# Diagonal blocks of the max pass as tasks of their own, in an attention layer with a feed-forward part

### What is the reference?

```python
mod = (_silu(c) @ wmod).reshape(8, 6, 1, -1)
sa, ca, ga, sb, cb, gb = ...                       # ga, gb are kept at least 0.25 away from 0
h = _layernorm(x) * (1 + ca) + sa
Q = ((h @ W_dq) @ W_uq), K = ((h @ W_dkv) @ W_uk), V = ((h @ W_dkv) @ W_uv)   # 16 heads of 16
scores = where(causal, Q K^T / 4, -inf)
x = x + ga * ((softmax(scores) @ V) @ W_o)
h = _layernorm(x) * (1 + cb) + sb
x = x + gb * ((h @ W1[b].T + b1[b]) @ W2[b].T + b2[b])                       # one W1, W2 per batch
```

### What was edited?

The diagonal block of 128 x 128 scores of each head is no longer part of a max tile. For each group and each block of queries a task `diag` computes the blocks of four heads into the scratch bank `sc`, ScalarE copies them to SBUF (`dg`, four buffers), GpSimd masks them in place, and VectorE reduces two such tasks with one instruction into `mxd`. The remaining max tiles are plain reductions over whole blocks to the left of the diagonal. The three partial maxima are merged into `mfin`. Diagonal tasks stand in the first eight of the twelve slots of the group before, ahead of the second score tile; other tasks move to other slots, GpSimd's work is ordered by slots, and the value blocks have 17 columns instead of 32.

```diff
-    for qb in range(T):
-        for k0 in range(0, (qb + 1) * P, NQ):
-            w = min(NQ, (qb + 1) * P - k0)
+    for qb in range(1, T):
+        for k0 in range(0, qb * P, NQ):
+            w = min(NQ, qb * P - k0)
             fit = min(GH, NQ // w)
             for h0 in range(0, GH, fit):
-                max_tiles.append((qb, h0, fit, k0, w, k0 + w == (qb + 1) * P))
+                max_tiles.append((qb, h0, fit, k0, w))
...
+    DIAG = [[("diag", g, qb) for qb in range(T)] for g in range(G + 1)]
     for g in range(1, G + 1):
-        place("pre" if g == G else "att", [g * NST - LEAD], [("max_t", g)])
+        kind = "pre" if g == G else "att"
+        place(kind, range((g - 1) * NST, (g - 1) * NST + T), DIAG[g])
+        place(kind, [g * NST - LEAD], [("max_t", g)])
...
-    place("pre", (26, 27, 28, 29), UPS[1])
-    place("post", (30, 31, 32, 34), LN2_T)
-    place("post", (35, 36, 37, 38), FFN)
+    place("pre", (32, 34, 35, 36), UPS[1])
+    place("post", (28, 29, 30, 31), LN2_T)
+    place("post", (37, 38, 39, 40), FFN)
+    SPLITS = (19, 20, 21, 23, 33, 35, 36, 37)
...
-    place("att", (39, 40, 41, 42), W2_T)
+    place("att", (25, 26, 27, 41), W2_T)
...
-    price = [nh * (w + 110) if diagonal else nh * w + 110 for _, _, nh, _, w, diagonal in max_tiles]
+    price = [nh * w + 150 for _, _, nh, _, w in max_tiles]
...
@@ GpSimd
+            def diag_maximum(b, phase, task):
+                _, g, qb = task
+                d = (b * G + g) * T + qb
+                block = dg[:, d % 4, :, :]
+                pool.wait_ge(s["scratch_taken"], taken(phase, task))
+                nc.gpsimd.affine_select(out=block, in_=block, compare_op=ALU.is_ge, fill=MASKED, base=0,
+                                        pattern=[[0, GH], [-1, P]], channel_multiplier=1)\
+                  .then_inc(s["diag_masked"], 1)
...
@@ ScalarE
+                elif name == "diag":
+                    d = (batch * G + task[1]) * T + i
+                    if d >= 4:
+                        act.wait_ge(s["diag_max"], d - 3)
+                    take(phase, task, dg[:, d % 4, :, :].rearrange("p h k -> p (h k)"), sc_)
...
@@ VectorE, maximum
-                if diagonal:
-                    for j in range(nh):
-                        scores = sm[:, n % 2, j * w:(j + 1) * w]
-                        last = nc.vector.tensor_tensor_reduce(
-                            out=scores, in0=scores, in1=mask_qk[:, NQ - w:NQ], scale=1.0, scalar=LOWEST,
-                            op0=ALU.add, op1=ALU.max, accum_out=dst[:, j:j + 1])
-                else:
-                    last = nc.vector.tensor_reduce(dst, sm[:, n % 2, 0:nh * w].rearrange("p (h k) -> p h k", h=nh), AX,
-                                                   ALU.max)
-                last.then_inc(s["max_taken"], 1)
+                nc.vector.tensor_reduce(dst, sm[:, n % 2, 0:nh * w].rearrange("p (h k) -> p h k", h=nh), AX,
+                                        ALU.max).then_inc(s["max_taken"], 1)
...
+            def diag_reduce(b, g, i):
+                d = (b * G + g) * T + 2 * i
+                dve.wait_ge(s["diag_masked"], d + 2)
+                nc.vector.tensor_reduce(mxd[:, g % 2, :, 2 * i:2 * i + 2].rearrange("p h q -> p q h"),
+                                        dg[:, d % 4:d % 4 + 2, :, :], AX, ALU.max).then_inc(s["diag_max"], 2)
...
@@ VectorE, iteration: ahead of the maxima of a slot
+                    g, i = slot // NST + 1, slot % NST // 2 - 1
+                    if slot % NST in (2, 4, 6, 8) and (g < G or pre):
+                        diag_reduce(b, g, i)
...
@@ TensorE, task_in
+                elif name == "diag":
+                    g = task[1]
+                    if i == 0:
+                        pe.wait_ge(stack_loaded[g % G], (batch + g // G) * 192 + 192)
+                    for j in range(GH):
+                        h = g % G * GH + j
+                        last = mm(sc_[:, j * P:(j + 1) * P], qs[0:ROWS, h, i * P:(i + 1) * P],
+                                  ks[0:ROWS, h, i * P:(i + 1) * P], start=True, stop=True)
...
@@ TensorE, weigh
-                    last = mm(u[j * VC:(j + 1) * VC, q0:NQ], vs[:, kb, g * GH + j, :], prob[:, n % 2, j, q0:NQ],
+                    last = mm(u[j * VC:j * VC + VD, q0:NQ], vs[:, kb, g * GH + j, :], prob[:, n % 2, j, q0:NQ],
...
@@ TensorE, iteration
                     score_tile(b, slot, 0)
                     for m in maxima[0:1]:
                         max_tile(b, *m)
+                    for kind, task in slot_tasks[slot]:
+                        if task[0] == "diag" and (kind == "att" or pre):
+                            task_in(phase, task, b)
                     score_tile(b, slot, 1)
```

More of the change, by code:

```diff
@@ L54, in build @@
     VC = 32
+    VD = DK + 1
     SCALE = DK ** -0.5
     max_tiles = []
-    for qb in range(T):
-        for k0 in range(0, (qb + 1) * P, NQ):
-            w = min(NQ, (qb + 1) * P - k0)
+    for qb in range(1, T):
+        for k0 in range(0, qb * P, NQ):
+            w = min(NQ, qb * P - k0)
             fit = min(GH, NQ // w)
             for h0 in range(0, GH, fit):
-                max_tiles.append((qb, h0, fit, k0, w, k0 + w == (qb + 1) * P))
+                max_tiles.append((qb, h0, fit, k0, w))
     NMAX = len(max_tiles)
@@ L97, in build @@
     place("post", ATTN_SLOTS, ATTN_OUT)
-    place("pre", (26, 27, 28, 29), UPS[1])
-    place("post", (30, 31, 32, 34), LN2_T)
-    place("post", (35, 36, 37, 38), FFN)
+    place("pre", (32, 34, 35, 36), UPS[1])
+    place("post", (28, 29, 30, 31), LN2_T)
+    place("post", (37, 38, 39, 40), FFN)
+    SPLITS = (19, 20, 21, 23, 33, 35, 36, 37)
     place("pre", (43, 44, 46), V[:-1])
-    place("att", (39, 40, 41, 42), W2_T)
+    place("att", (25, 26, 27, 41), W2_T)
+    for tasks in slot_tasks:
+        tasks.sort(key=lambda entry: entry[1][0] != "diag")
     class Phase:
@@ L120, in tasks_of @@
         return [task for tasks in slot_tasks for kind, task in tasks if kind in kinds]
-    PROLOGUE = LN1_T + DOWN + UPS[0] + V[:-1] + UPS[1] + [("max_t", 0)]
+    PROLOGUE = LN1_T + DOWN + UPS[0] + V[:-1] + UPS[1] + DIAG[0] + [("max_t", 0)]
     FIRST, STEADY, LAST = tasks_of("pre", "att"), tasks_of("pre", "att", "post"), tasks_of("att", "post")
@@ L140, in steady @@
         return Phase(to_steady + (b - 1) * len(STEADY), STEADY)
-    price = [nh * (w + 110) if diagonal else nh * w + 110 for _, _, nh, _, w, diagonal in max_tiles]
-    VECTOR_SLOTS = [(1000, (2, 3, 4, 5)), (700, (4, 6, 7, 8, 9, 10, 25, 26, 27, 28, 29)), (1300, (40, 41))]
+    price = [nh * w + 150 for _, _, nh, _, w in max_tiles]
+    VECTOR_SLOTS = [(1000, (2, 3, 4, 5)), (700, (4, 6, 7, 8, 9, 10, 25, 26, 27, 28, 29)), (1300, (41, 42))]
     def columns(slot):
@@ L196, in build @@
         ident_b = sb("ident_b", [P, P], BF16)
-        mask_qk = sb("mask_qk", [P, NQ], BF16)
         mask_kq = sb("mask_kq", [P, P], BF16)
@@ L209, in build @@
         siluT = sb("siluT", [P, KD, B])
-        gate = sb("gate", [B, 2, D])
-        gate_t = sb("gate_t", [B, 2, D])
         mods = sb("mods", [P, B, 8])
@@ L230, in build @@
         ks = sb("ks", [ROWS + 3, H, S], BF16)
-        vs = sb("vs", [P, T, H, VC])
+        vs = sb("vs", [P, T, H, VD])
         mx = sb("mx", [P, 2, GH, T])
-        mx2 = sb("mx2", [P, 2, GH, T - QB])
+        mx2 = sb("mx2", [P, 2, GH, T - QB - 1])
+        mxd = sb("mxd", [P, 2, GH, T])
+        mfin = sb("mfin", [P, GH, T])
+        dg = sb("dg", [P, 4, GH, P])
         mrow = sb("mrow", [GH * T, 2, 3, P], BF16)
@@ L253, in build @@
         rc = w2
+        gate = us[0:B, 0, 0:2 * D].rearrange("b (g d) -> b g d", g=2)
+        gate_t = us[0:B, 1, 0:2 * D].rearrange("b (g d) -> b g d", g=2)
         b1_b = xn[:].rearrange("p t d -> p (t d)")[:, 0:O]
@@ L271, in build @@
                  "split_step parts_stored b1_loaded "
-                 "scratch_ready scratch_taken max_scores max_taken m_final m_split_step m_loaded "
+                 "scratch_ready scratch_taken max_scores max_taken diag_masked diag_max m_merged m_final m_split_step m_loaded "
                  "scores exped probs_used u_taken sums_loaded inv_ready inv_stored inv_loaded "
@@ L299, in each_batch, with split @@
             iteration(B - 1, last_phase, False, True)
-        def split(eng, ops, a, phase, t):
+        def split(eng, ops, a, phase, t, only=None):
             for w in range(2):
                 for i in range(QH):
+                    if only is not None and w * QH + i != only:
+                        continue
                     n = (t * 2 + w) * QH + i
@@ L467, in iteration @@
                     load_stacks(b + 1, 1)
-                    store_parts(b + 1, 1)
                 max_rows(b, 3)
@@ L472, in iteration @@
                 if pre:
-                    load_stacks(b + 1, 2)
+                    store_parts(b + 1, 1)
                 if post:
@@ L476, in iteration @@
                 load_post(b)
+                if pre:
```

(100 more changed lines are left out.)

### What did one profiled run look like?

The page is one execution under the profiler, slowest core; times in us unless marked ns, Lnnn a source line. Parts: engine busy times, 40 slices in busy tenths (PEclk is TensorE's granted clock), DMA queues, the critical chain, the costliest instruction groups (busy, mean ns, idle before and its releaser), DMA issues.

```text
span 1504.3 us, 24761 instructions
## 1 busy us (share of the span) xinstructions
PE 1315.6 (87%) x8744; PEld 647.2 (43%) x8744; DVE 1117.8 (74%) x3284; ACT 772.9 (51%) x1106; POOL 332.1 (22%) x291
## 2 busy tenths in 40 slices
PE   2579989898998999989998999989998999989965
PEld 2224334444553445444544445544454445534434
DVE  5588767878778787778777787778878687768513
ACT  1216656465545565546564565445654565555630
POOL 5300330116001350015301260013501062010103
PEclk9769989999999999999999999999999999999987
DMA  2770286506762175604864086511865057520141
GB/s 86 135 147 30 62 151 120 111 11 128 152 143 59 44 156 118 137 29 90 149 144 101 1 148 167 112 55 55 148 144 107 29 110 145 114 87 11 36 117 38
DMA packets 99468, 147.73 MB, mean 98 GB/s; under 512 B 17608, under 2 KB 53896, under 8 KB 99344
## 3 DMA queue, kind: packets, MB, share of 16 engines
q1 hardware_dynamic: 99344, 146.15, 45.5%
HBM read 102.31 MB, written 34.62 MB: 91 GB/s over the span
## 4 chain that ended last, share of the span: by engine, by line
PE 62%; DVE 26%; issue 5%; DMA 3%; POOL 1%; SPq 1%; ACT 1%; DVEq 0%; ACTq 0%; POOLq 0%
PE sm L996 15%; PE u L1029 13%; PE st L1013 11%; DVE sm L735 8%; DVE mx L739 5%; DVE xn L721 4%; PE sc L963 3%; PE sc L978 3%; PE sc L983 3%; PE sc L942 2%; PE st L1011 2%; PE sc L935 2%; DVE mx L735 2%; PE sc L939 2%; PE sc L946 2%
## 5 line engine op out<-in xcount | busy, mean ns | idle before, releaser
L633 ACT ACTIVATE prob<-st 128x1024 f32<-128x1024 f32 (+3 forms) x768 | 590.4, 813 | 431.6 <-PE st L1013 428.1
L735 DVE CUSTOM_DVE_ANT_0 sm<-sm,mask_qk 128x128 f32<-128x128 f32 (+3 forms) x1024 | 484.0, 511 | 145.1 <-PE sm L996 138.9
L996 PE MATMUL sm<-ks,qs 96*128 96x512 bf16 (+3 forms) x1536 | 457.7, 339 | 118.4 <-DVE mx L735 78.3
L1013 PE MATMUL st<-qs,ks 99*128 99x512 bf16 (+3 forms) x1536 | 414.9, 332 | 0.6 <-ACT prob L633 0.5
L739 DVE TENSOR_REDUCE mx<-sm 128x1 f32<-128x512 f32 x512 | 336.2, 686 | 55.0 <-PE sm L996 53.3
L1029 PE MATMUL u<-prob,vs 128*32 128x512 f32 (+3 forms) x3072 | 329.2, 502 | 3.0 <-ACT us L621 2.7
L996 PEld LDWEIGHTS sm<-ks,qs 96*128 96x128 bf16 x1536 | 138.4, 98 | 411.3 <-DVE mx L735 220.5
L1011 PE MATMUL st<-mask_kq,ident_b 128*128 128x128 bf16 x1024 | 209.3, 224 | 7.7 <-DMA qs<-mrow 7.7
L1013 PEld LDWEIGHTS st<-qs,ks 99*128 99x128 bf16 x1536 | 151.4, 100 | 119.7 <-issue 21.5
L524 POOL TENSOR_TENSOR rstd<-var,half 128x8 f32<-128x8 f32 x16 | 26.3, 1643 | 656.2 <-DVE var L715 656.2
L735 DVE DVE_READ_ACCUMULATOR2_ANT mx<- 128x1 f32 x1024 | 142.6, 139 | 0.0
(11 more groups left out here) (124 smaller groups left out, 1038.7 us busy)
## 6 DMA issues: line engine op xcount, KB each, us to landing
parts_scratch<-parts SPq DMA_DIRECT2D x32, 768.0 KB, 7.4
qs<-parts_scratch SPq DMA_DIRECT2D x192, 128.0 KB, 4.7
ks<-parts_scratch SPq DMA_DIRECT2D x192, 128.0 KB, 7.4
w<-L_ffn_W_dram SPq DMA_DIRECT2D x16, 1024.0 KB, 5.3
xa<-L_attn_x_dram SPq DMA_DIRECT2D x8, 1024.0 KB, 5.7
uc<-us SPq DMA_DIRECT2D x128, 64.0 KB, 2.4
w<-L_attn_x_dram SPq DMA_DIRECT2D x8, 1024.0 KB, 5.7
w<-inv_scratch SPq DMA_DIRECT2D x16, 512.0 KB
```

The lines of the kernel that those rows point to most:

```text
L633: nc.scalar.activation(prob[:, n % 2, 2 * pair:2 * pair + 2, q0:NQ], st[:, pair, :, q0:NQ], ACT.Exp, scale=SCALE).then_inc(s["exped"], 1)
L735: last = nc.vector.tensor_tensor_reduce(out=scores, in0=scores, in1=mask_qk[:, NQ - w:NQ], scale=1.0, scalar=LOWEST, op0=ALU.add, op1=ALU. ...
L996: last = mm(sm[:, n % 2, j * w:(j + 1) * w], qs[0:ROWS, h, qb * P:(qb + 1) * P], ks[0:ROWS, h, k0:k0 + w], start=True, stop=True)
L1013: last = mm(st[:, pair, j, q0:NQ], ks[:, h, kb * P:(kb + 1) * P], qs[:, h, qh * NQ + q0:(qh + 1) * NQ], start=not diagonal, stop=True, ski ...
```

### What were the times without the change?

| | |
|---|---|
| Median of 3 runs | 1510.31 us |
| Profiled execution | 1506.01 us, span 1504.3 us |
| Granted TensorE clock, mean | 0.957 |
| TensorE matmul busy | 1315.6 us (87%) |
| VectorE busy | 1117.8 us (74%) |
| ScalarE busy | 772.9 us (51%) |
| GpSimd busy | 332.1 us (22%) |
| Chain that ended last | PE 62%, DVE 26%, issue 5%, DMA 3% |

### Did it help?

Slower: a run takes 2.0% more time than it did.

The kernel became slower: 1540.77 us median of 4 runs (1533.38 to 1547.14) against 1509.28 us of before (median of 4); the ratio is 1.0204, with a 95% interval of 1.0144 to 1.0265. The profiled execution took 1535.98 us, at a mean granted TensorE clock of 0.958.

The account below looks back on a forecast made before the run. TensorE bounds the kernel, held up by VectorE's max pass: 14 us per batch back, against 2 to 3 us for more matmuls, net about 11 us for each of eight batches, 90 us. Expected 1420 us, between 1370 and 1485.

Parts of the forecast that it names:

- What bounds the kernel: TensorE, held up by VectorE in the max pass: its weight loads waited 28.2 us in one batch for masked reductions.
- TensorE's idle time of 14.3 us in a batch: Taken as mostly waits for max banks; with delay hidden in modelled busy time, 14 us per batch were to come back.
- the stretch that the prediction took as its sign: Where VectorE is full, 14.6 of 15 us, TensorE falls to 10.7: read as VectorE holding TensorE up.
- What VectorE is spared: Max pass: 26.1 us instead of 31.8 per group, at least 5.7 us less, 23 us per batch, 182 us in all.
- Small matmuls: On TensorE, 96 more, smaller matmuls per batch over the same columns, estimated to cost 2 to 3 us.
- ScalarE and GpSimd taken as free: Per batch, 32 copies (19 us) on ScalarE, about half busy, and 32 masks on GpSimd, with room; no cost in the net.
- the way to the other side: Single scratch bank: TensorE waits out 256 copies of 0.6 us, 153 us lost against 90 gained, about 1573 us; slower 0.09.
- The four reductions per group: On VectorE, four reductions over two diagonal blocks each, adding at most 4 x 1.37 us per group.

### Why was the prediction wrong?

The prediction was 1420 us, 90 us less. The kernel took 1540.77 us, 31 us more than before.

**Main cause.** The diagonal blocks' new way through ScalarE, GpSimd and VectorE costs 115 us, and the relief it buys is worth 85 us (moved tasks and narrower value blocks included, which were not taken apart). Added step by step, in this order: with the diagonal matmuls alone it took 1425.7 us, with ScalarE's copies through the scratch bank 1473.0 us (+47), with VectorE's reductions of the copies 1525.8 us (+53), and with GpSimd's masks, which is the whole change, 1540.8 us (+15). No one of the three turns the sign by itself: the 47 and 15 us together are less than 85, and so are the 53 and 15.

**What bounds the kernel: right in the main, with one wait misread.** The prediction took TensorE to be held up by VectorE's masked reductions. With these gone, and nothing in their place but the matmuls, the kernel took 1425.7 us, 85 us less than before. That this lies near the 1420 us predicted is luck: the 1420 us were meant for the whole change, with its copies, masks and reductions. And not all of TensorE's idle time of 14.3 us in a batch was the length of masked reductions. The longest of these waits, before, was this one (VectorE, then TensorE; start us, us, instruction, idle before):

```profile
639.46 1.98 DVE L759 CAST mrow<-mrow_r 32x128 bf16<-32x128 f32 x1
641.48 2.33 DVE L761 TENSOR_TENSOR mrow<-mrow_r,mrow 32x128 bf16<-32x128 f32 x1
```

```profile
645.30 0.50 PE L996 MATMUL sm<-ks,qs 96*128 96x384 bf16 x1 [4.27 <-DVE mx L735]
```

It falls in the stretch that the prediction took as its sign, where VectorE was busy for 14.6 of 15 us and TensorE for 10.7 (630 to 645 us): it makes up nearly all that TensorE lacked there. VectorE gave the max bank back late because two short operations ahead of the reduction took 1.98 and 2.33 us instead of 0.21 and 0.28; both fell under a long operation of GpSimd, which is told below. Six of the eight batches before hold such a wait, 4.1 to 4.5 us each and 25.9 us together, of the 78.3 us of idle time that the profile puts down to masked reductions. The run with matmuls alone escaped it, so part of its 85 us is this.

**What VectorE is spared: mis-sized.** The prediction priced each masked reduction at 511 + 139 ns and took VectorE to be 182 us less busy. It became 79.4 us less (1117.8 to 1038.4). The order of time of VectorE before shows why:

```profile
638.10 0.14 DVE L735 DVE_READ_ACCUMULATOR2_ANT mx<- 128x1 f32 x1
638.10 0.33 DVE L735 CUSTOM_DVE_ANT_0 sm<-sm,mask_qk 128x128 f32<-128x128 f32 x1
638.35 0.14 DVE L735 DVE_READ_ACCUMULATOR2_ANT mx<- 128x1 f32 x1
638.35 0.33 DVE L735 CUSTOM_DVE_ANT_0 sm<-sm,mask_qk 128x128 f32<-128x128 f32 x1
```

The read of the accumulator runs beside the next reduction, and the next starts 0.25 us behind, not 0.33 + 0.14 us. Two durations of one engine were added that overlap. All masked reductions with their reads kept VectorE busy for 513.6 us, about 16 us a group, where the prediction had 20.8; the plain reductions went from 336.2 to 599.4 us, and the new ones over the diagonal blocks took 155.1 us.

**Small matmuls: no cause.** The 96 more matmuls per batch were priced at 2 to 3 us. TensorE's busy time grew by 11.7 us in all, 1.5 us for each of eight batches, and the run with them in place was 85 us faster than before.

**ScalarE and GpSimd taken as free: wrong.** The prediction saw an engine half busy and one with room, and priced the copies and masks at nothing. They cost 47 and 15 us. A diagonal task (the scores of one diagonal block for four heads) needs the one scratch bank, which the task of the slot before still holds: TensorE's matmuls stood idle 32.1 us in front of diagonal matmuls with the copies in place, and 0.0 us without (where the matmuls also stood at the end of a slot and not ahead of its second score tile, so the 47 us are for both). Named as the way to the other side was a wait for each of 256 copies at 0.6 us, 153 us; the kind was right, the size 47 us, 0.18 us for each. How much of it is the handover and how much ScalarE's own time was not tried. Of the masks, the profile shows that VectorE waited 30.6 us for them, and that TensorE's idle time for a max bank was 40.9 us with them and 29.2 us without.

**The four reductions per group priced as busy time alone: wrong.** They were in the sum at 5.5 us a group at most and measured 155.1 us over 32 groups, 4.8 us each, so the size was right; but putting them into the kernel cost 53 us. VectorE goes in order, and what lies behind them at the end of a group is the split of the row maxima, which the next group's first score tile waits for. Later by the reductions, the split fell under GpSimd's normalisation: a conversion that takes 0.21 us took 2.00 us, a subtraction of 0.28 us took 2.34 us, and TensorE stood idle 4.69 us at that group's end. In the trace with the reductions and without masks six such waits, 4.4 to 5.0 us each, add up to 28.3 us; with the copies and no reductions the waits at the same places were 0.3 to 0.4 us. What the rest of the 53 us is was not taken apart.

With GpSimd made to start its normalisation only behind that split, and nothing else changed, the whole changed kernel took 1511.2 us instead of 1540.8 us. These 29.5 us are more than the idle time: behind such a wait TensorE also ran at the lower granted clock for some us (0.50 from 655 to 660 us; 1.00 with the normalisation later). But they are no new cost of the change, as the kernel before had the same collision in the same place. They are a relief that did not come, and that the runs without the reductions did have. The same wait was not put into the kernel before, so the two kernels were not compared with the collision out of both.

**A wait that was not seen at all.** The change also moves the loads of a stack right ahead of the row maxima in SyncE's queue at the batch's end, and the small stores landed 4.6 us behind their issue instead of 1.9. With the two in the opposite order the kernel took 1526.6 us, 14 us less. In that run the collision with GpSimd was gone as well, because the normalisation began later, so the 14 us and the 29.5 us may overlap and cannot simply be added.

### What carries over to other kernels?

An engine with idle time is not free to take on work: price a new link in a chain by what it holds (a bank, a place in an in-order queue) and by what stands behind it on each engine. When an engine is relieved, look next for the short chain that ends each stage, here the split and store of a few maxima, because TensorE stood idle 4.6 to 4.9 us behind it in each of six batches, and look at which long operation on another engine it will meet. When a wait is put down to an engine, look at what that engine did just before: the longest waits for masked reductions were a stretched conversion and subtraction ahead of them. Two durations of one engine add up only if the order of time shows them one behind the other.

### What did the runs show of the hardware?

A long GpSimd operation held up some VectorE operations until it ended. Two of GpSimd's products over 128 x 1024 took 4.67 us together, from 646.92 us on; started under them, VectorE's conversion of 32 x 128 took 2.00 us instead of 0.21 (it ended at 649.36 us, and GpSimd's first product, of 2.36 us, at 649.28), the subtraction behind it 2.34 us instead of 0.28. The operations that read the maxima from PSUM did not stretch. The view of that tile over the whole run, after (least, median, most, in ns):

```profile
L794 DVE TENSOR_SCALAR mrow<-sc x32: 269/278/279, 93.7 to 1439.9; 32x128 bf16<-32x128 f32 x32
L796 DVE SCALAR_TENSOR_TENSOR mrow_r<-sc,mrow x32: 278/278/280, 94.0 to 1440.2; 32x128 f32<-32x128 f32 x32
L799 DVE CAST mrow<-mrow_r x32: 214/397/2250, 94.3 to 1440.5; 32x128 bf16<-32x128 f32 x32
L801 DVE TENSOR_TENSOR mrow<-mrow_r,mrow x32: 278/1264/2350, 94.6 to 1440.8; 32x128 bf16<-32x128 f32 x32
```

The Trainium skill, page "SBUF — State Buffer", section "Who interferes with whom", says that VectorE and GpSimd share one pair of SBUF ports under an exclusive lock, that a cast can take it in its two-port modes, that an operation with two SBUF inputs meets a GpSimd operation that reads SBUF, and that the second to issue "fully blocks". The trace agrees: the conversion and the subtraction, the latter with both inputs in SBUF, rose to 2250 and 2350 ns, while the two that read PSUM stayed within 280 ns.

TensorE's granted clock fell behind a long wait. The two stretches below, after, are the wait for the row maxima at that group's end (TensorE idle from 650.27 to 654.96 us) and the 5 us behind it (start and end in us, length, then PE, PEld, DVE, ACT and POOL busy, the granted clock, DMA):

```profile
650.00:655.00 5.00, 0.31 (x4) 0.08 (x3) 4.22 (x7) 0.86 (x2) 1.59 (x1) 0.84 0.08 12
655.00:660.00 5.00, 5.00 (x26) 2.67 (x27) 1.67 (x3) 3.02 (x4) 0.64 (x1) 0.50 0.54 203
```

TensorE was busy for 0.31 of 5 us, and then worked at 0.50, the level of 1.2 GHz. With the normalisation later, four stretches of 5 us over the same place (632 to 652 us) all stood at 1.00.
